# Gate and up products as seven half-size products instead of eight, with the weights split unit by unit

**Trace summary.** The page is one execution under the profiler, slowest core; times in us unless marked ns, Lnnn a source line. Parts: engine busy times, 40 slices in busy tenths (PEclk is TensorE's granted clock), DMA queues, the critical chain, the costliest instruction groups (busy, mean ns, idle before and its releaser), DMA issues.

```text
span 689.8 us, 11103 instructions
## 1 busy us (share of the span) xinstructions
PE 672.2 (97%) x3363; PEld 560.3 (81%) x3363; DVE 313.8 (45%) x741; ACT 295.7 (43%) x636; POOL 352.9 (51%) x266
## 2 busy tenths in 40 slices
PE   4999999998999999999999999999999999999998
PEld 3877888887888888888888888888888888887776
DVE  5588777646322224622212742232472224234665
ACT  3586553236534425634322654333464333344210
POOL 2366300413886674687676388686548777400000
PEclk9999999999999999999999999999999999999999
DMA  8893551301553444344443244443434434200113
GB/s 295 321 412 128 204 215 61 88 28 51 170 154 110 141 165 153 119 146 144 144 144 124 84 146 145 145 129 96 153 103 156 149 105 119 81 1 1 62 61 123
DMA packets 32898, 92.74 MB, mean 134 GB/s; under 512 B 5552, under 2 KB 6128, under 8 KB 31312
## 3 DMA queue, kind: packets, MB, share of 16 engines
q1 hardware_dynamic: 22160, 60.92, 26.5%
q0 software_dynamic: 10320, 30.94, 13.5%
q10 hardware_dynamic: 368, 0.29, 0.2%
HBM read 82.17 MB, written 9.96 MB: 134 GB/s over the span
## 4 chain that ended last, share of the span: by engine, by line
PE 90%; ACT 4%; DVE 3%; issue 2%; ACTq 1%; DMA 0%; DVEq 0%
PE psD L1478 10%; PE psD L1479 10%; PE psD L1480 10%; PE psG L1478 6%; PE psG L1480 6%; PE psG L1479 6%; PE psU L1480 6%; PE psU L1478 6%; PE psU L1479 6%; PE psD L1561 2%; PE psD L1563 2%; PE psD L1562 2%; PE psG L1485 1%; PE psG L1484 1%; PE psT L1485 1%
## 5 line engine op out<-in xcount | busy, mean ns | idle before, releaser
L617 POOL TENSOR_TENSOR gu_lo<-gu_raw,gu_hi 128x1024 fp32r<-128x1024 f32 x44 | 113.1, 2571 | 101.1 <-ACT gu_hi L698 98.3
L1357 DVE TENSOR_TENSOR act_f<-psU,silu 128x512 f32<-128x512 f32 x44 | 30.4, 692 | 187.4 <-ACT silu L889 99.3
L653 POOL DMA_INDIRECT ab<-in_ab,idx_tab x88 | 86.4, 982 | 20.8 <-issue 17.7
L889 ACT ACTIVATE silu<-psG 128x512 f32<-128x512 f32 x44 | 26.2, 596 | 152.5 <-issue 86.7
L1478 PE MATMUL psD<-act_hi,dn_hi 128*128 128x512 f32 x176 | 69.0, 392 | 0.0
L1479 PE MATMUL psD<-act_lo,dn_hi 128*128 128x512 f32 x176 | 69.0, 392 | 0.0
L1480 PE MATMUL psD<-act_hi,dn_lo 128*128 128x512 f32 x176 | 68.6, 390 | 0.0
L617 POOL TENSOR_TENSOR dn_lo<-dn_raw,dn_hi 128x512 fp32r<-128x512 f32 x44 | 57.4, 1304 | 20.8 <-ACT dn_hi L698 20.8
L1478 PE MATMUL psG<-x_hi,gu_hi 128*128 128x512 f32 x132 | 54.2, 411 | 0.6 <-ACT silu L889 0.6
L656 POOL DMA_INDIRECT ad_raw<-in_ab,idx_down x44 | 45.1, 1024 | 13.4 <-issue 13.4
L1480 PE MATMUL psG<-x_hi,gu_lo 128*128 128x512 f32 x132 | 51.7, 392 | 0.0
(11 more groups left out here) (372 smaller groups left out, 1716.2 us busy)
## 6 DMA issues: line engine op xcount, KB each, us to landing
gu_raw<-in_gu SPq DMA_DIRECT2D x44, 512.0 KB
dn_raw<-in_dn SPq DMA_DIRECT2D x44, 256.0 KB
cond_w_raw<-in_cond_w SPq DMA_DIRECT2D x8, 1024.0 KB, 8.1
x_all<-in_x_t SPq DMA_DIRECT2D x4, 1024.0 KB, 6.7
out_t<-x_all SPq DMA_DIRECT2D x15, 256.0 KB, 2.1
tok<-h_scratch SPq DMA_DIRECT2D x3, 1024.0 KB, 5.5
ab<-in_ab,idx_tab POOLq DMA_INDIRECT x88
kraw<-in_kern SPq DMA_DIRECT2D x1, 1024.0 KB
```

Of the source, the lines that this page charges most:

```text
L617: pool.tensor_tensor(dst, x, hi, ALU.subtract).then_inc(s, 1)
L653: pool.indirect_dma_start(ab[:, par, g, :], None, a["ab"], bass.IndirectOffsetOnAxis(idx_tab[:, NGT * t + g, fc:fc + 1], 0)).then_inc(S[f" ...
L889: act.activation(silu[:], psG[:], ACT.Silu).then_inc(S["silu_s"], 1)
L1357: dve.tensor_tensor(act_f[:], psU[:], silu[:], ALU.mult).then_inc(S["act_f_s"], 1)
```

**Starting point.**

| what | before |
|---|---|
| time, median of 3 | 693.86 us |
| span of the profiled execution (the slowest core's) | 689.8 us |
| PE busy | 672.2 us, 97% |
| PE's share of the chain that ended last | 90% |
| POOL busy | 352.9 us, 51% |
| DVE busy | 313.8 us, 45% |
| ACT busy | 295.7 us, 43% |
| POOL, gu_lo (44 of 128x1024) | 113.1 us, 2571 ns each |
| granted PE clock | 9 (90% or more) in all 40 slices |

**Reference program.**

```python
def lora_add(base, inp, A, B):
    Ab = A[layer_idx][lora_indices]
    Bb = B[layer_idx][lora_indices]
    t = jnp.einsum('bri,bni->bnr', Ab, inp)
    return base + jnp.einsum('bor,bnr->bno', Bb, t) * SCALE
gate = lora_add(jnp.einsum('bnh,fh->bnf', x, W_gate), x, A_gate, B_gate)
up = lora_add(jnp.einsum('bnh,fh->bnf', x, W_up), x, A_up, B_up)
act = jax.nn.silu(gate) * up
down = lora_add(jnp.einsum('bnf,hf->bnh', act, W_down), act, A_down, B_down)
```

**Patch.** A chunk's gate and up weights are taken as a 2 by 2 matrix of blocks: A11 and A12 are the two feature halves of gate, A21 and A22 those of up, each 256 features by 128 rows. The tokens of a block are taken as B11, B21 (the feature halves of the first 256 tokens) and B12, B22 (of the second 256). Seven products of 256 columns are formed from sums of these blocks, where there were eight before. Each unit is two feature tiles of three matmuls. DVE forms four weight sums per chunk (add_weights) and, once per token block, four token sums (sum_t); these are split into high and low parts like the rest. Partial results go on in the same PSUM bank: ACT copies a bank out between units (keep), and DVE adds the copy back at the end (final). The second operand of silu and of the product by up is now in SBUF.

The splits of gu are made unit by unit, 7 of 128x256 on ACT and on POOL in place of one of 128x1024 on each, into single buffers that are free once PE has used the unit. The load of the next chunk's gu waits for the last of the seven low parts. The low part of dn moves from POOL to DVE. The gathers of fix_a and fix_b are separated, and loads of the last layer's weights come later.

```diff
+U_A11, U_S1, U_A12, U_S2, U_S4, U_A22, U_S3 = range(UNITS_W)
+B11, B21, B12, B22, T1, T2, T4, T3 = range(2 * UNITS_X)
+X_OF = (B11, T1, B21, T2, B22, T4, T3)
...
             def load_gu(fc, n):
-                sp.wait_ge(S["gu_hi_s"], n)
-                sp.wait_ge(S["gu_lo_s"], n)
+                sp.wait_ge(S["gu_lo_s"], UNITS_W * n)
                 sp.dma_start(gu_raw[:], a["gu"][bass.ds(fc, 1), :, :].rearrange("f p n -> (f p) n")
                              ).then_inc(S["gu_in"], 16)
...
+            def low_gu(n):                                   # POOL
+                for u in range(UNITS_W):
+                    pool.wait_ge(S["gu_hi_s"], UNITS_W * n + u + 1)
+                    if u == U_S1:
+                        pool.wait_ge(S["gu_add"], len(SUMS) * n + 2)
+                    low(gu_lo[:, u, :], weight_sum(u), gu_hi[:, u, :], S["gu_lo_s"])
+            for n in range(NF * NTB):
+                if n + 1 < NF * NTB:
+                    low_gu(n + 1)
+                if n + 2 < NF * NTB:
+                    rows(n + 2)
...
+            def keep(k, ps, place):                          # ACT
+                act.wait_ge(S["u_ps"], place)
+                act.activation(snap[:, k, :], ps[:, 0:GT], ACT.Copy).then_inc(S["snap_s"], 1)
...
                 def step(fc, n, m, par):                     # ACT, one chunk, cut
+                    keep(0, psG, UNITS_W * n + U_A11 + 1)
+                    if more:
+                        high_gu(U_A11, after, n)
+                    keep(1, psU, UNITS_W * n + U_S1 + 1)
+                    if more:
+                        high_gu(U_S1, after, n)
+                        high_gu(U_A12, after, n)
                     act.wait_ge(S["dn_in"], 16 * (n + 1))
                     high(dn_hi[:, par, :], dn_raw[:], S["dn_hi_s"])
+                    keep(2, psG, UNITS_W * n + U_S2 + 1)
+                    if more:
+                        high_gu(U_S2, after, n)
+                    act.wait_ge(S["fin_s"], 4 * n + 2)
+                    act.wait_ge(S["act_f_s"], n)
+                    act.activation(silu[:], silu[:], ACT.Silu).then_inc(S["silu_s"], 1)
+                    if more:
+                        high_gu(U_S4, after, n)
+                        high_gu(U_A22, after, n)
+                    keep(3, psG, UNITS_W * n + U_S3 + 1)
+                    if more:
+                        high_gu(U_S3, after, n)
+                        high_bu(1 - par, m + par)
...
                 def step(fc, n, m, par):                     # DVE, one chunk, cut
+                    add_weights(0, n + 1, n)
+                    final(silu[:, 0:GT], 0, psX, n)
+                    add_weights(1, n + 1, n)
+                    low(dn_lo[:, par, :], dn_raw[:], dn_hi[:, par, :], S["dn_lo_s"])
+                    final(silu[:, GT:TB], 1, psU, n)
+                    add_weights(2, n + 1, n)
+                    add_weights(3, n + 1, n)
+                    final(act_f[:, 0:GT], 2, psX, n)
+                    final(act_f[:, GT:TB], 3, psG, n)
+                    dve.tensor_tensor(act_f[:], act_f[:], silu[:], ALU.mult).then_inc(S["act_f_s"], 1)
...
+            def unit(u, t, n):                               # PE
+                ps = (psG, psU, psX, psG, psU, psX, psG)[u][:, 0:GT]
+                pe.wait_ge(S["gu_lo_s"], UNITS_W * n + u + 1)
+                for k in range(2):
+                    mm = product(ps, both(gu_hi, gu_lo, al, u, slice(k * P, k * P + P)),
+                                 both(XT[t], xt_lo, al, X_OF[u], k, al), k == 0 and u not in (U_S2, U_S4, U_S3), False)
+                mm.then_inc(S["u_ps"], 1)
...
-                    gate_or_up(0, psG)
-                    gate_or_up(1, psU)
+                    unit(U_A11, t, n)
+                    unit(U_S1, t, n)
+                    unit(U_A12, t, n)
+                    lora(0, 0, psX)
+                    pe.wait_ge(S["snap_s"], 4 * n + 1)
+                    unit(U_S2, t, n)
+                    pe.wait_ge(S["snap_s"], 4 * n + 2)
+                    unit(U_S4, t, n)
+                    lora(0, 1, psU)
+                    pe.wait_ge(S["fin_s"], 4 * n + 1)
+                    unit(U_A22, t, n)
+                    pe.wait_ge(S["snap_s"], 4 * n + 3)
+                    unit(U_S3, t, n)
+                    lora(1, 0, psX)
```

More of the change, by code:

```diff
@@ L152, in sem @@
             return ctx.enter_context(nc.semaphore(name))
+        const_at = top["at"]
         const = sb("const", [P, CONST_N], F32)
@@ L330, in two_layers @@
         tok0 = sb("tok0", [P, SUB, D], F32)
-        wf_hi = sb("wf_hi", [P, C, D], F32R, at=tok0_at)
-        wf_at = top["at"]
+        xt_lo = sb("xt_lo", [P, 2 * UNITS_X, 2, GT], F32R, at=tok0_at)
+        late_at = top["at"]
         ae = sb("ae", [P, C, 2 * R2], F32R)
@@ L494, in scattered, with weight_sum @@
                 eng.wait_ge(S[f"c_st{ring}"], 16 * (len(range(ring, NBLK, RING)) - 1))
+        def weight_sum(u):
+            raw = {U_A11: 0, U_A12: 1, U_A22: 3}
+            if u in raw:
+                return gu_raw[:, raw[u] * 2 * P:(raw[u] + 1) * 2 * P]
+            return s_two[:] if u == U_S2 else gu_sum[:, u, :]
         def ae_of(t):
@@ L582, in body, with load @@
             def body(t):
-                def load(fc, j, par):
-                    n = NF * t + fc
+                def load(fc, n, m, par):
                     if not last(fc):
                         load_gu(fc + 1, n + 1)
+                    elif t < NTB - 1:
+                        load_gu(0, n + 1)
+                    if isinstance(fc, int) and fc == 1 and t == NTB - 1:
+                        sp.wait_ge(S["tg_ps"], NTB)
+                        sp.dma_start(wf_raw[:], a["wf"]).then_inc(S["late_in"], 16)
                     sp.wait_ge(S["dn_hi_s"], n)
@@ L591, in load @@
                                  ).then_inc(S["dn_in"], 16)
-                chunks(sp, load, 2, 1)
-                if t < NTB - 1:
-                    load_gu(0, NF * t + NF)
+                chunks(sp, t, load, 2, 1)
             for t in range(NTB):
@@ L636, in _, with fixed_a, fixed_b, rows @@
             pool.wait_ge(S["idx_tab_ready"], 4)
-            def fixed(t):
+            def fixed_a(t):
                 pool.wait_ge(S["at_ps"], NGT * t)
[L641 to L651, removed]
+                for g in range(NGT):
+                    pool.indirect_dma_start(fix_a[:, g, :], None, fix_rows,
+                                            bass.IndirectOffsetOnAxis(idx_fix[:, NGT * t + g, 0:1], 0)
+                                            ).then_inc(S["fix_in"], 16)
+            def fixed_b(t):
+                pool.wait_ge(S["h0t_ps"], C * NTB)
+                pool.wait_ge(S["h_ps"], C * t)
+                for g in range(NGT):
+                    pool.indirect_dma_start(fix_b[:, g, :], None, fix_rows,
+                                            bass.IndirectOffsetOnAxis(idx_fix[:, NGT * t + g, 1:2], 0)
+                                            ).then_inc(S["fixb_in"], 16)
+            def rows(n):
+                (t, fc), par = divmod(n, NF), n % 2
+                pool.wait_ge(S["bu_hi_s"], max(n - 1, 0))
+                pool.wait_ge(S["bu_lo_s"], max(n - 1, 0))
+                pool.wait_ge(S["ad_ps"], max(n - 1, 0))
                 for g in range(NGT):
@@ L658, in rows @@
                                         ).then_inc(S[f"ad_in{par}"], 16)
[L660 to L692, removed]
+            def low_gu(n):
[4 more added lines that the diff above has]
+                    low(gu_lo[:, u, :], weight_sum(u), gu_hi[:, u, :], S["gu_lo_s"])
+            fixed_a(0)
+            rows(0)
+            rows(1)
+            low_gu(0)
+            for n in range(NF * NTB):
+                t, fc = divmod(n, NF)
+                if n + 1 < NF * NTB:
+                    low_gu(n + 1)
+                if n + 2 < NF * NTB:
+                    rows(n + 2)
+                if fc == 1:
+                    fixed_b(t)
+                if last(fc, 1) and t < NTB - 1:
+                    fixed_a(t + 1)
         @block.scalar
@@ L790, in high_h0, with high_gu, high_bu @@
                     high(HT0[t % 2][0][:, c, :], H0_BANK[c][:], S["h0t_hi"])
[L792 to L799, removed]
+            def high_gu(u, n, k=None):
+                if k is not None:
+                    act.wait_ge(S["u_ps"], UNITS_W * k + u + 1)
+                if u == U_A11:
+                    act.wait_ge(S["gu_in"], 16 * (n + 1))
+                if u in SUMS:
+                    act.wait_ge(S["gu_add"], len(SUMS) * n + SUMS.index(u) + 1)
+                high(gu_hi[:, u, :], weight_sum(u), S["gu_hi_s"])
+            def high_bu(par, m):
+                act.wait_ge(S[f"ab_in{par}"], 16 * NGT * (m + 1))
                 high(bu[:, par], ab[:, par, :, P:STAB], S["bu_hi_s"])
+            def keep(k, ps, place):
+                act.wait_ge(S["u_ps"], place)
+                act.activation(snap[:, k, :], ps[:, 0:GT], ACT.Copy).then_inc(S["snap_s"], 1)
```

(161 more changed lines are left out.)

172 lines of the change are left out of this document (95 added, 77 removed).

**Outcome.** The kernel now needs 22.3% more time.

The kernel takes 851.06 us (median of 4, 843.83 to 857.24) against 693.83 us before: the ratio is 1.223, 95% interval 1.217 to 1.229. So the kernel is 155 us slower where 11 us less were forecast.

What follows compares the result with a forecast made beforehand. TensorE (about 9.25 us a chunk) and the load-and-split loop (9.0 to 9.5) were to give a period of 9.3 to 9.5, gaining 11 to 20 us, less 4 at block starts: 683 us, 8 in 10 between 669 and 706.

Steps and rivals of the forecast that it cites:

- TensorE's price: TensorE per chunk: 42 matmuls of 256 columns at 0.12 us replace 24 of 512 at 0.23, saving 0.5 us.
- The load-and-split loop: Single raw weight buffer: 3.5 us load plus 5.5 to 6 us to the last low part, 9.0 to 9.5 us.
- POOL's split: Low parts on POOL: 0.65 us for 256 columns, from 1.29 for 512, so 4.6 us for seven.
- Block starts: Starts of the four token blocks: token sums and their splits come on top, 4 us taken back in all.
- The other side: Gathers and weight loads collide after the last low part; loop about 10 us a chunk, kernel about 708; slower 0.26.

Runs made afterwards that it cites:

- the named causes out: Changed kernel without gu loads, sums and splits after the first chunk, ad's transposition into psX, register loads, and token sums from the second block: 702.9 us, ratio 1.016.

**Why the prediction was wrong.**

**The main cause.** TensorE got its gain, and the work on operands and results around it took that back many times over: the kernel became 155 us slower. Left out in this order, each on top of the one before, the loads, sums and splits of the weights unit by unit gave back 63 us (849 to 786 us), the transposition of the down rows into a PSUM bank that a unit of TensorE also writes, with the wait for their split there, 44 more (to 742 us; 5 of the 44 are the transposition itself, 0.12 us a chunk), and the register loads of item columns with the later blocks' token sums 39 more (to 703 us). Nearly all of it is work on ACT, DVE and POOL that stands between two units of TensorE. By themselves two of the causes count less, as each hides behind another: with the down rows split in SBUF alone the kernel took 832 us, without the register loads alone 827 us. The prices include what TensorE lost at the lower of its two clocks, to which it fell after waits: some 38 us, by an estimate given at the end.

**TensorE's price: right.** The prediction took 0.12 us for a matmul of 256 columns and about 9.25 us of TensorE's work per chunk, 0.5 us less than before. With the weight work left out TensorE was busy without a gap at a granted clock of 1.00, and a quiet chunk took 9.33 us, where it had taken 9.76 before.

**The load-and-split loop: right mechanism, its size missed.** The next load of weights waits for the last low part that POOL makes of this one. The prediction put 3.5 us for the load and 5.5 to 6 us from landing to the last low part, 9.0 to 9.5 us in all. Measured were 3.5 and 7.2, with 0.2 more to the next issue, and the chunk became 10.86 us long. The term that failed is POOL's split, put at 0.65 us by halving one of twice the width. It took 0.71 us at best, 0.88 on average (271 us in 308), and up to 1.2 us beside a DVE operation with two operands in SBUF: 6.4 us for the seven of the chunk measured, not 4.6. The kernel after shows the collision outright (timelines of DVE and POOL, then of ACT and TensorE):

```profile
356.91 0.42 DVE L1417 TENSOR_TENSOR silu<-psU,snap 128x256 f32<-128x256 f32 x1
357.24 3.06 DVE L1314 TENSOR_TENSOR gu_sum<-gu_raw,s_two 128x256 f32<-128x256 f32 x1
...
357.20 0.75 POOL L657 TENSOR_TENSOR gu_lo<-gu_raw,gu_hi 128x256 fp32r<-128x256 f32 x1
357.91 0.74 POOL L657 TENSOR_TENSOR gu_lo<-gu_sum,gu_hi 128x256 fp32r<-128x256 f32 x1
358.61 0.73 POOL L657 TENSOR_TENSOR gu_lo<-gu_raw,gu_hi 128x256 fp32r<-128x256 f32 x1
359.30 0.71 POOL L657 TENSOR_TENSOR gu_lo<-s_two,gu_hi 128x256 fp32r<-128x256 f32 x1
...
360.40 0.42 ACT L735 ACTIVATE gu_hi<-gu_sum 128x256 fp32r<-128x256 f32 x1 [2.41 <-DVE gu_sum L1314]
...
361.44 0.43 PE L1625 MATMUL psG<-tg_hi,bu 128*128 128x256 f32 x1 [2.11 <-ACT snap L845]
```

The sum of 256 columns takes 0.42 us elsewhere; here it ends only after four POOL splits in a row. The Trainium skill, "SBUF — State Buffer", section "SBUF: two separate sides", says that a DVE operation with two SBUF inputs and a GpSimd operation that reads SBUF take a shared pair of ports exclusively, for a whole instruction. The trace agrees: with one operand in PSUM DVE's additions of that width took 0.41 to 0.43 us all through the kernel, beside POOL's splits too.

This hold cost TensorE time. ACT's next high part waits 2.41 us for the sum, a copy of psG stands behind it on ACT, and TensorE waits 2.11 us for the copy. It happens once in each of the first three token blocks, where two more gathers stand ahead of POOL's splits, and that chunk takes 12.9 to 13.4 us where quiet ones take 10.9. With the weight work left out it took 9.3 us.

**POOL's total was never summed.** The prediction weighed the loop but not POOL's own chunk, seven splits and three gathers; gathers came in only on its way to a slower kernel. With the loads of weights left out, and the splits kept, POOL ran without a gap but for 0.2 to 0.3 us of issue ahead of each gather, in chunks of 10.39 us. The single weight buffer, on which the loop rested, adds only 0.5 us to that.

**Block starts: the step that failed most.** The prediction put the token sums and their splits at 4 us for all four token blocks, and put the last chunks of a block at nothing. By the starts of silu, one per chunk, the three passages from a block's last chunk to the next block's first took 92.8 us in place of 57.5, the three intervals ahead of each of them, nine in all, 126.5 in place of 87.8, the first interval of each block, four in all, 46.3 in place of 29.3, and the first silu came 13 us later. That is 104 us together, of which the loop's 1.1 us a chunk would be some 14. Three things meet there. Register loads of 2.6 us, which cost nothing before, came between two additions of which TensorE waits for the second: without them those nine intervals fell from 126.5 to 108.6 us. The copies of h_all (2.2 us on DVE) stand ahead of the split of the down rows, for which unit A12 now waits because both use psX: 3.15 us at the start of the second block. And the token sums' splits come last on DVE before the first units: in the first block TensorE waits 5.7 us for the first of them, and 5.9 us more for the split of the down rows behind the others. How the block ends divide between the token sums and the rest was not measured alone.

**A wait that the diff showed and the prediction passed over.** Unit A12 writes 256 columns of psX, and only after DVE has split the transposed down rows, which stand in the first 128 of them; the trace has 55.4 us of this wait. The Trainium skill, "PSUM — Partial Sum Buffer", section "PSUM bank collisions raise a hardware error", says that two engines may not use one bank in the same 32 partitions at once, even at different columns; so half-used banks are not free ones. No run here shows a collision. The total of that wait was a poor price: with the split taken out of psX alone the kernel took 17 us less, and in quiet chunks other waits took its place.

**The other side.** The strongest way to a slower kernel was named as this loop at 10 us a chunk and 708 us in all, with gathers and both weight loads colliding. The loop did run slow, at 10.86 us, but not by its load, which took 3.5 us as before: the chain behind it was 1.2 to 1.7 us longer than put. At 1.1 us in 44 chunks that is 48 us at most of the 155; the starts and ends of the blocks, which this way priced at the same 4 us, made most of the rest.

**What to carry to other kernels.**

When a change saves TensorE columns by making its units smaller, sum every other engine's chunk first, issue time and gathers included, and compare each with TensorE's new chunk: here TensorE's fell to 9.3 us and POOL's rose to 10.4. An engine with idle time hides things in it, such as register loads, block sums and copies; walk through the stages where these stand, not only the quiet one. And take the longest entry of the waits as a place, not a price: the price comes from leaving the thing out.

**What the runs showed of the hardware that was not expected.**

- A DVE sum of two SBUF operands was held for 3.06 us behind POOL splits that followed each other without a gap, where it takes 0.42 us alone. The splits beside such a DVE operation took up to 1.2 us in place of 0.71.
- Loading eight item columns into registers takes DVE 2.57 us, 0.32 us each; with constants in their place the gap is gone.
- TensorE's granted clock fell after waits. Its mean was 0.951 in the kernel after (1.000 before), and 0.69 in the first chunk of the second block (the first row below). TensorE had just waited 2.39 us, worked through one unit, and waited 3.15 us. When it worked again the granted clock was 0.50, the lower of its two levels (1.2 GHz in place of 2.4), and matmuls of 256 columns started 0.21 us apart; after work without a gap it was 1.00 again, and they started 0.12 us apart.

```profile
core 0: us, PE busy (x) PEld busy (x) DVE busy (x) ACT busy (x) POOL busy (x), PEclk, DMA share, GB/s
327.35:338.25 10.90, 6.89 (x41) 6.25 (x39) 7.17 (x27) 7.00 (x30) 4.27 (x6) 0.69 0.01 4
330.76:334.13 3.37, 3.37 (x16) 3.37 (x16) 1.48 (x4) 1.35 (x3) 0.30 (x1) 0.50 0.01 2
334.34:336.73 2.39, 2.39 (x21) 2.34 (x20) 1.34 (x3) 1.22 (x4) 1.94 (x3) 1.00 0.04 10
```

In the whole timeline of TensorE 363 matmuls are followed at the distance of the lower clock, 0.21 us for 256 columns and 0.43 us for 512. From what each loses by it I estimate 38 us, against 1 us in the kernel before and 4 to 5 us with the named causes out, where the mean clock was 0.993. It is one reason why TensorE was busy 709 us for fewer columns than it had done in 672, and 655 us with the causes out.
